# A two-layer latent-attention kernel: small loads moved forward, weight folds moved into the waits of norms, copies halved and doubled by DMA

## The chip, the cores and the metric

The kernel runs on 1 core of one Trainium2 chip, as one program. The metric is device time in microseconds (us) of that core, the median of several executions. The engines are PE (TensorE; PEld is its weight load), DVE (VectorE), ACT (ScalarE), POOL (GpSimd) and SP (SyncE, which here issues every transfer). SBUF is the on-chip memory, PSUM the memory that PE writes, in 8 banks of 512 f32 columns.

## The reference, cut

`x` is (1, 64, 256), the context `ctx_512` is (1, 6272, 64). Six residual steps follow each other, each on a layer norm of `x`:

```python
x = x + _L0_xattn_ref(_layernorm(x), ctx_512, ...)  # a: 16 heads, causal: sees 64 context rows
x = x + _L0_attn_ref(_layernorm(x), ...)            # b: gated projection 256 -> 2 x 512 -> 256, softmax(-dt)
x = x + _L0_ffn_ref(_layernorm(x), ...)             # c: 8 experts of 256, two with low-rank terms
x = x + _L1_xattn_ref(_layernorm(x), ctx_512, ...)  # d: the long one, below
x = x + _L1_attn_ref(_layernorm(x), ...)            # e: 32 heads over 64 rows
x = x + _L1_ffn_ref(_layernorm(x), ...)             # f: 32 experts, top 8

# d: S = 64 queries, H = 16 heads, 6272 context rows of 64
q_big = rope(einsum('bshk,hkq->bshq', (x @ Wq.T).reshape(1, 64, 16, 128), w_kc_q))
kv_r  = rope(kv_c)
q_r   = einsum('bshq,hqr->bhsr', q_big, W_qr)
k_r   = einsum('bld,hdr->bhlr', kv_r, W_kr)
attn  = softmax(einsum('bhsr,bhlr->bhsl', q_r, k_r))
ctx_c = einsum('bhsl,bld->bhsd', attn, kv_r)
out   = einsum('bhsd,hkd->bhsk', ctx_c, w_kc_kv) -> (64, 16 * 128) @ Wo.T
```

## The kernel before, in words

Each engine has one list of instructions in a fixed order (a Python function per engine), and semaphores (`ev(name)`) order the engines; every place in a list is chosen by hand. Matrices keep 64 rows of `x`. The stages run as a, b, c, d, e, f.

Stage d is rewritten. The two key weights are multiplied into the query side beforehand (`fold_keys`, four groups, PE 1201; ACT copies them to `x_qk`), so that the roped context itself serves as keys and values. The output weights are folded likewise: `fold_output(n)` (PE 1349, four groups of four heads) multiplies `x_kckv` into `x_wo`, and ACT's `output_weights(n)` (578) writes the result over `x_wo`, four copies for each group: both halves of 64 partitions get the same data.

The context has 49 tiles of 128 rows, in 13 key groups of 4 tiles (the last has one). `turn_keys(n)` (PE 1300) transposes a group into PSUM bank n % 2; ACT's `keys_high(n)` copies the high part, `keys_twice(n)` copies that again into the other tile, DVE's `keys_low(n)` (915) takes the rest. A group waits until the group two before it is split, since they share a bank.

The queries of the first 8 heads: `first_queries` (x_wq), ACT's `queries_back`, `wide_part` (x_kcq), DVE's `rotate`, `last_queries`, then a high and a low part (`queries_high`, `queries_low`). The other 8 heads' queries (`first_query`, `wide_query`, line by line) are woven into the first maxima. 128 columns of queries make 4 blocks for 8 heads.

Then for each block and key slice `max_scores` (PE 1435) and `maximum` (DVE 972), 20 of them before the first unit starts; `largest(0)`, `max_row(0)` (PE 1445) and `shift(0)` put the row maxima into the scores. Three units follow (8 heads and 20 tiles; the same heads and 29 tiles; the other heads and 49 tiles): scores, `exp_scores` (ACT), `weigh` (PE 1469), sums of the probabilities on POOL and DVE; the maxima of the next unit run inside the present one. `output(u)` (PE 1485) reads `x_wo` in the third unit.

A norm is a chain DVE, POOL (a power, `norm_scale`), DVE, PE (`turn_x`, a transpose), DVE (`turned_twice`). While PE waits, `keep_warm(n, b)` (1136) puts n bf16 matmuls of 512 columns into bank b; the counts stand in `W`.

SP issues the loads in the order of its list (366); all are on one queue. The second stage waits for `b` (dt broadcast to 128 partitions, columns, temp) on DVE (835) and for `bw` (1.5 MB) on PE (1239); `fold_keys` waits for `wr` (1.0 MB), `fold_output` for `wo` (2.5 MB), `first_queries` for `wq` (2 MB), `wide_part` for `kcq` (1.5 MB). POOL multiplies the context by its cosines in two parts (456), between the powers of the first and the second norm.

## Time and profile before

| | us |
|---|---|
| median of 3 runs (287.71 to 290.94) | 289.16 |
| the profiled execution | 289.6 |
| its span, first to last instruction | 287.5 |
| PE busy (93% of the span) | 266.9 |
| DVE busy (60%) | 171.3 |
| ACT busy (37%) | 106.5 |
| POOL busy (31%) | 88.1 |
| mean granted clock of TensorE, of full speed | 0.947 |

Busy times are those of the profiled execution. A matmul's end is modelled, since matmuls are pipelined. The granted clock is the share of full speed (2.4 GHz) that the throttle gave to PE: 0.50 is 1.2 GHz. Idle time is put down to what released the engine from its wait; where several were awaited, to the one that came last. Idle time of an engine that is not the bottleneck costs nothing.

### The profile page before, as it was taken

Reading aid. Unit: us, or ns where it says so; the run is one execution under the profiler, and the core shown is the slowest. Engines: PE = TensorE matmul, PEld = TensorE weight load, DVE = VectorE, ACT = ScalarE, POOL = GpSimd, SP = SyncE. Lnnn points to the kernel's source line nnn. Section 1 sums busy time; section 2 is a strip of 40 time slices with the busy share of each in tenths; the row PEclk is TensorE's granted clock in tenths of the full one; section 3 lists DMA queues with packets and bytes.
Section 4 is the critical chain, followed back from the end, with each engine's and each line's share of the span. In section 5 each row is a group of like instructions: output and inputs, shape, how many; then the busy total and the mean of one; then the engine's idle time right before and its main releaser. Section 6 shows DMA issues by size and latency. Waiting matters only on the chain.

```text
span 287.5 us, 3870 instructions
## 1 busy us (share of the span) xinstructions
PE 266.9 (93%) x1445; PEld 153.4 (53%) x1445; DVE 171.3 (60%) x361; ACT 106.5 (37%) x198; POOL 88.1 (31%) x77
## 2 busy tenths in 40 slices
PE   8999999798768979999999999999999999999995
PEld 2448635596547755654456654365544435535442
DVE  2649574532347866586688988454574575573542
ACT  2232345323951562444333443452525540020410
POOL 1450000000000096386977778442514200000000
PEclk9999999955859977999999999999999999999999
DMA  6999999600000000008999000000000007000000
GB/s 193 390 369 409 430 423 431 258 0 1 0 2 0 0 2 0 1 0 278 399 259 220 8 0 0 0 3 0 0 1 2 0 0 284 19 0 0 2 0 9
DMA packets 7089, 31.59 MB, mean 110 GB/s; under 512 B 1184, under 2 KB 1632, under 8 KB 5664
## 3 DMA queue, kind: packets, MB, share of 16 engines
q1 hardware_dynamic: 7072, 31.36, 30.2%
q8 instruction: 11, 0.18, 0.3%
q14 instruction: 6, 0.05, 0.1%
HBM read 31.29 MB, written 0.07 MB: 109 GB/s over the span
## 4 chain that ended last, share of the span: by engine, by line
PE 75%; DVE 13%; ACT 4%; DMA 3%; SPq 2%; issue 1%; POOL 0%; DVEq 0%
PE ps L1474 17%; PE ps L1442 8%; PE ps L1460 8%; DVE key_max L980 6%; PE ps L1466 6%; PE ps L1140 4%; PE ps L1612 4%; DMA vec<-temp 3%; PE ps L1288 2%; SPq L369 2%; PE ps L1371 2%; PE ps L1630 2%; PE ps L1495 2%; PE ps L1380 2%; PE ps L1207 2%; ACT x_wo L585 2%
## 5 line engine op out<-in xcount | busy, mean ns | idle before, releaser
L476 POOL TENSOR_TENSOR den_pool<-den_pool,probs 128x512 f32<-128x512 f32 x53 | 68.8, 1298 | 47.7 <-ACT probs L659 43.5
L659 ACT ACTIVATE probs<-ps 128x512 f32<-128x512 f32 x98 | 54.2, 600 | 76.3 <-PE ps L1466 71.0
L980 DVE TENSOR_REDUCE key_max<-ps 128x1 f32<-128x484 f32 (+2 forms) x104 | 61.2, 650 | 19.3 <-PE ps L1442 19.1
L1474 PE MATMUL ps<-probs,kv 128*64 128x512 f32 x196 | 49.3, 611 | 0.9 <-ACT probs L659 0.9
L1442 PE MATMUL ps<-keys,q_hh 128*128 128x484 f32 (+2 forms) x104 | 41.5, 443 | 3.4 <-DVE key_max L980 3.2
L1460 PE MATMUL ps<-q_hh,keys 128*128 128x512 f32 x98 | 40.7, 420 | 0.2 <-ACT probs L659 0.2
L1466 PE MATMUL ps<-q_lm,keys 66*128 66x512 f32 x98 | 39.5, 406 | 0.0
L997 DVE TENSOR_TENSOR ps<-ps,probs 128x512 f32<-128x512 f32 x34 | 23.8, 700 | 21.0 <-ACT probs L659 19.0
L1140 PE MATMUL ps<-warm_data 128*128 128x512 bf16 x114 | 31.5, 411 | 1.1 <-DVE warm_data L824 1.1
L1442 PEld LDWEIGHTS ps<-keys,q_hh 128*128 128x128 f32 x104 | 20.2, 202 | 18.6 <-DVE key_max L980 15.1
L1460 PEld LDWEIGHTS ps<-q_hh,keys 128*128 128x128 f32 x98 | 18.6, 190 | 18.8 <-issue 13.0
L444 POOL TENSOR_TENSOR vec<-vec,cst 64x1 f32<-64x1 f32 (+1 forms) x6 | 3.4, 569 | 72.6 <-DVE vec L701 67.8
L1474 PEld LDWEIGHTS ps<-probs,kv 128*64 128x64 f32 x196 | 12.0, 138 | 22.6 <-ACT probs L659 11.9
L919 DVE TENSOR_TENSOR keys<-ps,keys 64x512 fp32r<-64x512 f32 (+1 forms) x13 | 8.4, 652 | 22.9 <-ACT keys L568 22.8
L1466 PEld LDWEIGHTS ps<-q_lm,keys 66*128 66x128 f32 x98 | 19.1, 195 | 2.8 <-DVE q_lm L1025 0.5
L1140 PEld LDWEIGHTS ps<-warm_data 128*128 128x128 bf16 x114 | 10.8, 104 | 14.7 <-issue 5.7
L1306 PE MATMUL ps<-cst,kv 128*66 128x128 f32 x49 | 9.2, 323 | 3.9 <-DVE keys L919 3.9
L568 ACT ACTIVATE keys<-ps 66x512 fp32r<-66x512 f32 (+1 forms) x13 | 7.3, 562 | 14.7 <-PE ps L1306 14.7
L1612 PE MATMUL ps<-l_gu,xT 128*64 128x384 f32 x64 | 10.9, 489 | 0.0
L585 ACT ACTIVATE x_wo<-ps 64x512 f32<-64x512 f32 x16 | 9.4, 590 | 1.9 <-PE ps L1354 1.6
L480 POOL CAST q_lm<-q_lm 64x512 fp32r<-64x512 f32 x1 | 0.6, 602 | 27.8 <-DVE q_lm L951 27.8
L1306 PEld LDWEIGHTS ps<-cst,kv 128*66 128x66 f32 x49 | 6.0, 139 | 5.6 <-issue 5.2
(240 smaller groups left out, 314.0 us busy)
## 6 DMA issues: line engine op xcount, KB each, us to landing
l_gu<-c_gu SPq DMA_DIRECT2D x2, 2048.0 KB, 16.5
l_gu<-f_gu SPq DMA_DIRECT2D x1, 3072.0 KB, 11.8
l_gu<-f_gu SPq DMA_DIRECT2D x1, 2112.0 KB, 7.9
...
```

What stands on the lines that cost most here:

```text
L476: pool.tensor_tensor(acc, acc, probs[:, (UNIT_BASE[u] + t) % PROBS, :], ALU.add).then_inc(ev(done), 1)
L585: act.activation(heads[half * L:half * L + L, :, e, :], src, ACT.Copy).then_inc(ev("wo_fold"), 1)
L659: act.activation(probs[:, n % PROBS, :], bank(SCORE_BANK[n % 3], GQ), ACT.Exp).then_inc(ev("probs"), 1)
L980: dve.tensor_reduce(key_max[:, UNIT_GROUP[u], j, k:k + 1], bank(MAX_BANK[n % 3], b - a), AX, ALU.max).then_inc(ev("key_max"), 1)
L997: dve.tensor_tensor(dst, acc, probs[:, (UNIT_BASE[u] + t) % PROBS, :], ALU.add).then_inc(ev(done), 1)
L1140: pe.matmul(bank(b), warm_data[:, :], warm_data[:, :].unsqueeze(1).broadcast_to([P, BANK // P, P]), start=True, stop=True)
L1306: ins = pe.transpose(bank(n % 2, P, (t % 4) * P, rows=slice(0, L + 2)), kv[:, t, :], ident)
L1442: pe.matmul(bank(MAX_BANK[n % 3], b - a), q_hh[:, g * GQ + j * P:g * GQ + (j + 1) * P], keys[:, a:b], start=True, stop=True).then_inc(ev(" ...
L1460: pe.matmul(bank(SCORE_BANK[n % 3], GQ), keys[:, at_k:at_k + P], q_hh[:, g * GQ:(g + 1) * GQ], start=True, stop=False)
L1466: pe.matmul(bank(SCORE_BANK[n % 3], GQ), keys1[0:L + 2, at_k:at_k + P], low_queries(u)[0:L + 2, :], start=False, stop=True).then_inc(ev("s ...
L1474: pe.matmul(bank(ACC_BANK[u], GQ, rows=slice((t % 2) * L, (t % 2) * L + L)), kv[:, UNIT_FIRST[u] + t, 0:L], probs[:, (UNIT_BASE[u] + t) % ...
L1612: ins = pe.matmul(bank(2 + u % 4, 4 * F_I, rows=slice(e * S, e * S + S)), xT[:, d, 0, :], l1_gu[:, d, 2 * u + e, :], start=(d == 0), stop= ...
```

## The change

- SP: the `b` loads go ahead of the context and rope loads; `wr` ahead of `bw`; `wo` ahead of `wq` and `kcq`. A new wait for all folds, and two transfers (`wo_twice`, 512 KB each) that copy one half of `x_wo` to the other.
- `fold_keys(0)` moves from behind the b projection ahead of the second norm's turn; its copy on ACT ahead of the sigmoids. The 16 warm matmuls there become 4 before and 6 after it.
- Stage c: the transposes of the first two products (`turn_c(0)`) stand ahead of the last gate-up pair; the second half's copy is split between ACT and DVE; `turn_keys(1)` moves behind the sum.
- Fourth norm: `fold_output(0)`, `fold_output(1)` and key groups 1 and 2 in PE's wait (before: groups 2 and 3). `W["d_norm"]` stays 5; two warm matmuls follow the turn.
- Each fold is copied by two ACT instructions instead of four. The third fold stands between the wide queries and the last queries, the fourth behind the last maxima, with its copies between exponentials of the first unit.
- Key groups 9 to 12 are turned and split between the first 8 maxima; DVE splits group 7 and 8 last before them.

```diff
--- before.py
+++ after.py
@@ -99,13 +99,14 @@
...
 C_SUM_BANK = 6
+MID_BANK, MID_AT = (2, 2, 3, 4), (0, 256, 0, 0)
...
 Q_BANK = (2, 4)
-FOLD_BANK = (4, 6, 1, 2)
-FOLD_OPS = 4
+FOLD_BANK = (4, 3, 6, 4)
+FOLD_OPS = 2
@@ -177,12 +178,12 @@
-W = dict(start=9, xT=3, a_xT=2, a_softmax=8, a_probs=2, a_o=2, a_oT=2, b_norm=16, b_gate=1, c_norm=2,
-         max=0, q_high=5, d_norm=5, max_row=1, e_norm=16, e_xT=2, e_softmax=14, e_probs=1, e_o=2, e_oT=2, f_norm=11)
+W = dict(start=9, xT=3, a_xT=2, a_softmax=8, a_probs=2, a_o=2, a_oT=2, a_out=4, b_norm=6, b_gate=1, c_norm=2,
+         max=0, q_high=2, d_norm=5, max_row=1, e_norm=16, e_xT=2, e_softmax=14, e_probs=1, e_o=2, e_oT=2, f_norm=11)
 LOADS = dict(x=1, cst=1, actx=1, awkv=1, awq=1, awo=1, b=3, bw=2, cgu_first=1, lora=3, cgu=1, cdown=1, ctx0=1, ctx1=1,
-             rope0=1, rope1=1, wr=2, wo=2, wq=1, kcq=1, fwr=1, ebias=2, ew=2, fgu=2, fgu_late=1, fdown=6)
+             rope0=1, rope1=1, wr=2, wo=2, wo_twice=2, wq=1, kcq=1, fwr=1, ebias=2, ew=2, fgu=2, fgu_late=1, fdown=6)
@@ -373,18 +374,18 @@
...
             load("awkv", a_wkv[:, :], dram["a_wkv"])
+            load("b", dt_row[:, :], dram["dt"].partition_broadcast(P))
+            load("b", columns, dram["columns"])
+            load("b", temp, dram["temp"].partition_broadcast(P))
...
                     load("awo", a_wo[:, :, :], dram["a_wo"])
-            load("b", dt_row[:, :], dram["dt"].partition_broadcast(P))
-            load("b", columns, dram["columns"])
-            load("b", temp, dram["temp"].partition_broadcast(P))
+            load("wr", x_wqr[:, :, :], dram["x_wqr"])
+            load("wr", x_wkr[:, :, :], dram["x_wkr"])
...
             load("bw", b_wout[:, :, :], dram["b_wout"])
-            load("wr", x_wqr[:, :, :], dram["x_wqr"])
-            load("wr", x_wkr[:, :, :], dram["x_wkr"])
@@ -394,16 +395,21 @@
...
             load("cdown", l0_down[:, :, :, :], dram["c_down"])
+            load("wo", x_kckv[:, :, :], dram["x_kckv"])
+            load("wo", x_wo[:, :, :], dram["x_wo"])
...
             load("kcq", x_kcq[:, :, :], dram["x_kcq"])
-            load("wo", x_kckv[:, :, :], dram["x_kckv"])
-            load("wo", x_wo[:, :, :], dram["x_wo"])
...
+            sp.wait_ge(ev("wo_fold"), X_H // 4 * FOLD_OPS)
+            folded = x_wo[:, :, :].rearrange("p (n e) d -> p n e d", e=2)
+            for e in range(2):
+                load("wo_twice", folded[(1 - e) * L:(2 - e) * L, :, e, :], folded[e * L:e * L + L, :, e, :])
@@ -532,16 +538,21 @@
+            def keys_folded(n):
+                act.wait_ge(ev("qk_fold_psum"), n + 1)
+                act.activation(x_qk[:, n // 2, 8 * (n % 2):8 * (n % 2) + 8, :],
+                               bank(QK_BANK[n], rows=slice(0, X_HALF)).rearrange("p (h d) -> p h d", h=8),
+                               ACT.Copy).then_inc(ev("qk_fold"), 1)
+            keys_folded(0)
...
                 act.activation(b_sig[:, hs, :], b_clip[:, hs, :], ACT.Sigmoid).then_inc(ev("b_sigmoid"), 1)
...
+            for n in range(1, 4):
+                keys_folded(n)
@@ -561,6 +572,10 @@
...
                 act.activation(c_mid[:, j, :], bank(2 + j, C_F), ACT.Silu).then_inc(ev("c_silu"), 1)
+                if j == 2:
+                    act.wait_ge(ev("c_midT_psum"), 1)
+                    act.activation(c_midT[:, 0:2, :, :], bank(MID_BANK[0]).rearrange("p (j f q) -> p j f q", j=2, f=2),
+                                   ACT.Copy).then_inc(ev("c_midT"), 1)
@@ -581,8 +596,7 @@
...
                     src = bank(FOLD_BANK[n], rows=slice(e * L, e * L + L)).rearrange("p (c d) -> p c d", c=2)
-                    for half in range(2):
-                        act.activation(heads[half * L:half * L + L, :, e, :], src, ACT.Copy).then_inc(ev("wo_fold"), 1)
+                    act.activation(heads[e * L:e * L + L, :, e, :], src, ACT.Copy).then_inc(ev("wo_fold"), 1)
@@ -601,49 +615,31 @@
-            def mid_turned(n):
-                act.wait_ge(ev("c_midT_psum"), n + 1)
-                act.activation(c_midT[:, 2 * n:2 * n + 2, :, :],
-                               bank(2 + n).rearrange("p (j f q) -> p j f q", j=2, f=2),
-                               ACT.Copy).then_inc(ev("c_midT"), 1)
-            mid_turned(0)
-            keys_high(0)
-            mid_turned(1)
+            act.wait_ge(ev("c_midT_psum"), 2)
+            act.activation(c_midT[:, 2, :, :], bank(MID_BANK[2], 2 * P, MID_AT[2]).rearrange("p (f q) -> p f q", f=2),
+                           ACT.Copy).then_inc(ev("c_midT"), 1)
...
             act.activation(lora_m[:, :], bank(7, S), ACT.Copy).then_inc(ev("lora_m"), 1)
-            keys_high(1)
-            keys_twice(0)
-            keys_twice(1)
-            for n in range(2, 5):
+            for n in range(KGROUPS):
...
                 keys_twice(n)
+                if n in (1, 2):
+                    output_weights(n - 1)
+                if n == 2:
+                    queries_back(0)
                 if n == 3:
-                    queries_back(0)
-            keys_high(5)
-            queries_back(1)
-            keys_twice(5)
-            keys_high(6)
-            keys_twice(6)
-            output_weights(0)
-            keys_high(7)
-            keys_twice(7)
-            output_weights(1)
-            for n in range(8, KGROUPS):
-                keys_high(n)
-                keys_twice(n)
-                if n == 8:
+                    queries_back(1)
+                if n == 5:
+                    output_weights(2)
+                if n == 6:
...
             queries_back(2)
-            output_weights(2)
...
                                ACT.Copy).then_inc(ev("q_wide"), 1)
-            output_weights(3)
@@ -661,6 +657,8 @@
...
                     exp_scores(u, t)
+                    if u == 0 and t == 2:
+                        output_weights(3)
@@ -909,6 +907,9 @@
...
                                          ALU.mult, ALU.mult).then_inc(ev("c_mid"), 1)
+            dve.wait_ge(ev("c_midT_psum"), 2)
+            dve.tensor_copy(c_midT[:, 3, :, :], bank(MID_BANK[3], 2 * P, MID_AT[3]).rearrange(
+                "p (f q) -> p f q", f=2)).then_inc(ev("c_midT_dve"), 1)
@@ -921,7 +922,6 @@
...
             keys_low(0)
-            keys_low(1)
@@ -952,21 +952,20 @@
-            norm("d", res[:, :], nrm[:, :], lambda: keys_low(2))
+            norm("d", res[:, :], nrm[:, :], lambda: keys_low(1))
+            turned_twice("d", 5)
+            keys_low(2)
             keys_low(3)
-            turned_twice("d", 5)
+            rotate(0)
             keys_low(4)
-            rotate(0)
+            rotate(1)
...
             keys_low(6)
-            rotate(1)
-            keys_low(7)
-            keys_low(8)
...
             queries_low(0, q_lm0[0:L, :])
-            for n in range(9, KGROUPS):
-                keys_low(n)
+            keys_low(7)
+            keys_low(8)
@@ -1041,6 +1040,8 @@
...
                 maximum(0, m)
+                if m < GH and m % 2:
+                    keys_low(9 + m // 2)
@@ -1232,6 +1233,8 @@
+            keep_warm(W["a_out"], 0)
+            fold_keys(0)
@@ -1247,7 +1250,6 @@
-            fold_keys(0)
@@ -1267,6 +1269,14 @@
...
+            def turn_c(n):
+                for j in range(2 * n, 2 * n + 2):
+                    pe.wait_ge(ev("c_mid"), j + 1)
+                    for f in range(2):
+                        ins = pe.transpose(bank(MID_BANK[j], P, MID_AT[j] + f * P), c_mid[:, j, f * P:(f + 1) * P], ident)
+                ins.then_inc(ev("c_midT_psum"), 1)
@@ -1296,6 +1306,8 @@
...
                 ins.then_inc(ev("c_gu"), 1)
+                if j == 2:
+                    turn_c(0)
@@ -1309,37 +1321,28 @@
-            def turn_c(n):
-                pe.wait_ge(ev("c_mid"), 2 * n + 2)
...
-            turn_c(0)
+            def down_c(j):
+                for f in range(2):
+                    for e in range(2):
+                        pe.matmul(bank(C_SUM_BANK, D, rows=slice(e * S, e * S + S)), c_midT[:, j, f, e * S:e * S + S],
+                                  l0_down[:, f, 2 * j + e, :], start=(j + f == 0), stop=False)
+            loaded(pe, "cdown")
+            pe.wait_ge(ev("c_midT"), 1)
+            down_c(0)
+            down_c(1)
+            turn_c(1)
             turn_keys(0)
-            loaded(pe, "cdown")
-            down_c(0)
-            turn_c(1)
-            turn_keys(1)
...
             ins.then_inc(ev("lora_m_psum"), 1)
-            down_c(1)
+            down_c(2)
+            pe.wait_ge(ev("c_midT_dve"), 1)
+            down_c(3)
@@ -1355,12 +1358,15 @@
+            turn_keys(1)
+            loaded(pe, "wo")
+            fold_output(0)
             turn_keys(2)
-            turn_keys(3)
-            keep_warm(W["d_norm"], 4)
...
-            turn_x("d", nrm, "d", 5, warm=(0, 7))
+            fold_output(1)
+            keep_warm(W["d_norm"], 7)
...
+            turn_x("d", nrm, "d", 5, warm=(2, 7))
@@ -1409,26 +1415,23 @@
...
             first_queries(QHK_BANK[0], range(0, GH // 2)).then_inc(ev("qhk_psum"), 1)
-            turn_keys(4)
+            turn_keys(3)
...
             first_queries(QHK_BANK[1], range(GH // 2, GH)).then_inc(ev("qhk_psum"), 1)
+            turn_keys(4)
+            pe.wait_ge(ev("wo_fold"), 2 * FOLD_OPS)
+            wide_part(1)
             turn_keys(5)
-            wide_part(1)
-            turn_keys(6)
-            loaded(pe, "wo")
-            fold_output(0)
+            fold_output(2)
...
             last_queries(0, range(0, GH // 2))
-            turn_keys(7)
-            fold_output(1)
-            turn_keys(8)
+            turn_keys(6)
...
             last_queries(0, range(GH // 2, GH)).then_inc(ev("q_psum"), 1)
-            turn_keys(9)
-            turn_keys(10)
-            turn_keys(11)
-            pe.wait_ge(ev("wo_fold"), 2 * FOLD_OPS)
+            turn_keys(7)
+            turn_keys(8)
+            pe.wait_ge(ev("wo_fold"), 3 * FOLD_OPS)
@@ -1485,6 +1488,7 @@
...
                 g = UNIT_GROUP[u]
+                loaded(pe, "wo_twice")
@@ -1502,26 +1506,21 @@
...
                 max_scores(0, m)
-                if m == 2:
-                    turn_keys(KGROUPS - 1)
...
                     first_query(GH + m)
-                elif m == GH:
-                    pe.wait_ge(ev("keys_low"), KGROUPS)
-                    fold_output(2)
-                elif m <= 2 * GH:
-                    wide_query(m - 1)
-                elif m == 2 * GH + 1:
-                    pe.wait_ge(ev("q_low"), 1)
-                    fold_output(3)
+                    if m % 2:
+                        turn_keys(9 + m // 2)
+                elif m < 2 * GH:
+                    if m == GH:
+                        pe.wait_ge(ev("keys_low"), KGROUPS)
+                    wide_query(m)
             pe.wait_ge(ev("q_wide"), 2)
+            fold_output(3)
...
             for t in range(3):
-                pe.wait_ge(ev("wo_fold"), min(3 + t, 4) * FOLD_OPS)
...
             pe.wait_ge(ev("q_shift"), 1)
-            pe.wait_ge(ev("wo_fold"), X_H // 2 - 1)
@@ -1540,6 +1539,7 @@
...
                     if u == 0 and k == QUERIES_STEP:
+                        pe.wait_ge(ev("wo_fold"), 4 * FOLD_OPS)
```

## Rows read from the trace of the kernel before

**Rows 1.** Windows by stage: us, busy per engine (instructions), granted clock, DMA share, GB/s

```profile
22.00:33.00 11.00, 11.00 (x106) 9.71 (x106) 8.09 (x18) 2.61 (x5) 0.64 (x2) 1.00 1.03 415
...
51.50:55.20 3.70, 1.89 (x12) 0.90 (x10) 3.34 (x8) 2.33 (x4) 0.54 (x1) 1.00 0.84 333
55.20:70.00 14.80, 13.83 (x76) 12.78 (x76) 3.54 (x8) 2.98 (x6) 0.00 (x0) 0.54 0.02 7
70.00:83.00 13.00, 9.06 (x70) 6.45 (x70) 6.61 (x13) 10.98 (x19) 0.60 (x1) 0.76 0.01 1
83.00:104.00 21.00, 17.94 (x113) 13.38 (x111) 14.43 (x27) 9.45 (x16) 3.85 (x4) 0.90 0.00 0
104.00:125.00 21.00, 20.50 (x96) 13.02 (x97) 13.62 (x25) 8.32 (x15) 13.64 (x12) 0.84 0.01 1
```

**Rows 2.** Windows of half a microsecond, same columns

```profile
56.00:56.50 0.50, 0.50 (x6) 0.50 (x5) 0.00 (x0) 0.00 (x0) 0.00 (x0) 0.78 0.20 49
```

**Rows 3.** Timeline, PE: start, us, engine, line, operation, [idle before <- releaser]

```profile
53.96 0.33 PE L1150 MATMUL ps<-cst,nrm 64*128 64x64 f32 x2 [0.90 <-DVE nrm L705]
...
55.22 2.68 PE L1371 MATMUL ps<-xT,x_wq 128*128 128x64 f32 x16 [0.93 <-DVE xT L749]
...
79.63 0.60 PE L1306 MATMUL ps<-cst,kv 128*66 128x128 f32 x4 [2.23 <-DVE keys L919]
...
89.16 0.50 PE L1442 MATMUL ps<-keys,q_hh 128*128 128x512 f32 x1 [1.01 <-DVE key_max L980]
...
102.97 0.43 PE L1451 MATMUL ps<-ident_r,q_max_pad 128*66 128x128 f32 x4 [2.05 <-DVE q_max_pad L1011]
```

**Rows 4.** Timeline, ACT and DVE from the output weights to the maxima

```profile
72.11 2.44 ACT L585 ACTIVATE x_wo<-ps 64x512 f32<-64x512 f32 x4 [0.66 <-PE ps L1354]
...
88.09 0.28 DVE L919 TENSOR_TENSOR keys<-ps,keys 64x128 fp32r<-64x128 f32 x1 [3.77 <-ACT keys L568]
...
89.61 4.26 DVE L980 TENSOR_REDUCE key_max<-ps 128x1 f32<-128x512 f32 x7
```

**Rows 5.** Timeline, second norm and its stage (SPq: the issue of a transfer)

```profile
10.41 0.49 SPq L369 DMA_DIRECT2D x_wkr<-x_wkr  x1
...
15.65 3.10 POOL L456 TENSOR_TENSOR kv<-ctx_sb,rope_sb 128x1536 f32<-128x1536 f32 x1 [1.26 <-DMA rope_sb<-rope]
...
17.02 3.63 PE L1140 MATMUL ps<-warm_data 128*128 128x512 bf16 x16
...
17.60 0.69 DVE L836 TENSOR_REDUCE vec<-dt_row 128x1 f32<-128x512 f32 x1 [1.65 <-DMA vec<-temp]
...
19.66 0.70 POOL L444 TENSOR_TENSOR vec<-vec,cst 64x2 f32<-64x2 f32 x1 [0.90 <-DVE vec L713]
...
21.94 3.65 PEld L1245 LDWEIGHTS ps<-xT,b_win 128*128 128x128 f32 x32 [0.49 <-DMA b_wout<-b_wout]
...
26.85 0.43 DVE L865 TENSOR_TENSOR b_z<-b_z,b_sig 128x256 f32<-128x256 f32 x1
...
28.55 1.94 PE L1255 MATMUL ps<-b_wout,b_z 128*64 128x256 f32 x8
```

**Rows 6.** Transfers: tile, engine, count, KB, us from issue to landing

```profile
x_wkr<-x_wkr SPq DMA_DIRECT2D x1, 256.0 KB, 13.6
```

**Rows 7.** Chain that ended last: start us, us, engine, tile, line

```profile
25.72 2.57 PE ps L1207 x32
...
51.03 0.43 DVE res L817
...
93.03 1.01 PE ps L1354 x8
...
114.17 2.01 PE ps L1407 x32
```

**Rows 8.** Timeline, PE, third stage

```profile
45.00 1.95 PE L1327 MATMUL ps<-l_down,c_midT 128*64 128x256 f32 x16 [0.34 <-ACT c_midT L607]
```

**Rows 9.** Costliest groups: count | busy us, mean ns | idle before, releaser

```profile
L919 DVE TENSOR_TENSOR keys<-ps,keys 64x512 fp32r<-64x512 f32 (+1 forms) x13 | 8.4, 652 | 22.9 <-ACT keys L568 22.8
```

17 lines of the change are left out of this document (removed).

## The prediction, as it was put on record

> **What bounds the kernel now.** The median is 289.16 us. The profiled execution took 289.6 us, of which its span is 287.5 and 2.1 lie around it; the sum below is made against 289.6, which stands 0.4 above the median.
>
> I read the stretches first [rows 1]. PE is busy nearly everywhere, so busy shares say little; the column to look at is the granted clock. It is 1.00 until 55.2 and then 0.54, 0.76, 0.90 and 0.84. With two levels, 2.4 and 1.2 GHz, a mean of 0.54 over 14.8 us is 13.6 us at the lower one; the next rows give 6.2, 4.2 and 6.7 us. In 55.2:70 PE and its weight loads are busy almost all the time (13.83 and 12.78 us), at half speed. So this stretch has time to give back although hardly anything in it waits.
>
> Next, when the clock falls and what PE did before. It falls in 56.0:56.5 [rows 2]. The timeline [rows 3] shows two waits of PE just before, in the fourth norm: 0.90 us for the normed input and 0.93 us for its transposed copy. The other two falls (the means of 70:83 and 104:125) follow a wait of 2.23 us for split keys and one of 2.05 us for the query maxima. Behind a wait of 1.01 us at 89.16 I see none: the low time of 83:104 fits the end of the second fall.
>
> Then the other engines from the first queries (55.22) to the row maxima (102.97), 47.75 us [rows 3]. ACT is busy 10.98 of 13.0 us in 70:83 [rows 1], with blocks of four copies of folded output weights, 2.44 us each [rows 4]; they delay the key copies that DVE and then PE wait for. DVE begins its 20 maxima at 88.4 only, 3.77 us of which it waits for the last key group, since all splits stand ahead of them [rows 4]. The maxima run at 0.61 each (7 in 4.26).
>
> Last, the first stages [rows 5]: DVE waits 1.65 us for the three small loads of the second norm's stage (the last, temp, releases it at 17.60).
>
> **The change part by part.**
>
> *dt first.* DVE's reduction can start 1.65 earlier; the residual add behind it then waits for the product that PE ends just ahead of 17.02, so 1.1 us are freed at most (reduction and reciprocal end near 18.3 now). The price: the rope loads land later by what the three loads take, 0.6 (256 KB at the 415 GB/s of rows 1) to 2.1 (from the rope product's release near 15.5 to 17.6). POOL's second rope product, 3.10 us from 15.65, stands ahead of the power of the second norm on POOL's queue; it would end at 19.4 to 20.8 instead of 18.75, and the power, now at 19.66, would follow it. So of the 1.1 nothing is sure; what hides a loss is the next edit.
>
> *Fold weights ahead of the b weights.* PE waits for both b weights before its projection, which now starts at 21.94. The wr weights (1.0 MB) were last of this batch and landed at 10.41 + 13.6 = 24.0 [rows 5, 6]. With the same bytes in another order the b weights are last, so the projection starts at about 24.05: +2.1. The wr weights now have 1.5 MB less ahead, 3.8 us at 415 GB/s, and land at 20.2. PE, free at 17.0, does 4 warm matmuls (16 took 3.63 [rows 5]: 0.9), waits 2.2 us, does the first fold (16 of 32 in 2.57, so 1.3 [rows 7]), 6 warm ones (1.4) and the turn with its copy (1.26, as from 53.96 to 55.22): 24.1, together with the loads. POOL's lateness (power by 20.8, then 2.3 to the projection, as now from 19.66 to 21.94) is covered. Behind the projection one fold is left instead of two. The gate ends 1.6 us after the projection (27.28 against 25.72 [rows 5, 7]), which covers that fold. The out product starts at 24.05 + 3.75 + 1.6 + 0.1 = 29.5, against 28.55: **+0.9**.
>
> Here the landings follow the order of issue. The Trainium skill, "DMA: Bandwidth & Descriptors", section "Queues, rings and completion order", says that completion is not first in, first out for an issuing engine. If the fold weights landed with the whole batch, at 24.0, PE's fold, warm matmuls, turn and copy would follow that, the out product would be some 3.9 later, and the sum would come to 279.6 instead of 275.7; I stay with the order of the rows.
>
> *The early wait and the clock.* The 2.2 us that PE waits for the fold weights are as long as waits behind which the clock fell [rows 3]. No row shows a wait here. From below 0: the clock may hold. From above 8: half of some 16 us, the length of the first low stretch (13.6 and part of 6.2). Nine 512-column warm matmuls follow within this stage, and behind the second fall the clock is back within the 4.2 low us of 83:104, so I take **+2.0**, nearer the lower end.
>
> *The third stage.* Half of the transposed products is turned before the last gate-up pair. This takes out PE's 0.34 us wait [rows 8] and moves one key group (about 0.5) behind the sum: **-0.8**. DVE's new copy of a quarter goes ahead of its two rope sums, which only later keys need; by the count of its work they end before the sum is ready. From 0 to -1.2.
>
> *The fourth norm.* Now 4.2 us from the sum (51.03 [rows 7]) to the first queries (55.22). In between PE gets two key groups (0.5 each), two output folds (1.01 each at full clock [rows 7]) and its 5 warm matmuls (1.1): 4.1. From the turn to the first query 1.26 as now: 5.4, **+1.2**. The norm itself (2.9) runs beside it. PE's waits shrink from 1.8 to about 0.5 us, so the clock holds. It rests on the output weights having landed: the queue runs dry near 55.5 (333 and then 7 GB/s [rows 1]); with the query weights (2.0 and 1.5 MB) now behind, they land 8.8 us before that, near 47, and are needed at 51. The query weights land near 52 and 55.5 and are needed at 56.4 and 58.8. All covered, by 3 us at least.
>
> *First queries to row maxima, at full clock.* PE: two query blocks (the projection's shape, 32 in 3.65), two wide ones (at the key folds' pace, 2.57), the last queries (32 in 2.01), one output fold (1.01), six key groups (0.55, from 0.60 with its tail [rows 3]: 3.3), so 12.5; the queries are done at 11.6, before the last two key groups. ACT's copy 0.6, DVE's second copy 0.6, one split and two key splits at 0.68 (13 at a mean of 0.652, one of 0.28 [rows 4, 9]): DVE begins maxima at about 15. Then 20 at 0.61 and four late key splits between them (three at 0.68, one at 0.28): 14.5, and 0.95 to the row maxima as now. That is 30.5; I add 1.0 for handovers between engines, mainly PE's wait in the middle of the maxima until DVE has split the last keys. 31.5 instead of 47.75: **-16.2**. In it are the two folds moved out, half of ACT's copies gone, and the low clock. From -9 (below) to -17.2.
>
> *Copies doubled by DMA.* The trace has no copy from SBUF to SBUF. From below nothing, from above the 13.6 us of a load in a backlog [rows 6]. The doubled weights are read by the output products of the third unit, some 90 us after the last fold is copied: nothing, either way. SP's wait stands ahead of waits that end later. Without that cover it would be the whole transfer.
>
> *First unit.* PE now has its last output fold beside the last two maxima, so its wait before the row maxima falls from 2.05 to about 0.8 and the clock should hold; 6.7 us at half clock are gone. DVE's 32 maxima run beside them, and two ACT copies (1.2) now stand ahead of the fourth exponential. From 0 to -2.4; I take **-1.0**.
>
> Sum: +0.9 +2.0 -0.8 +1.2 -16.2 -1.0 = -13.9; 289.6 - 13.9 = 275.7, and 275.3 against the median. I predict 275.5.
>
> **Rivals.**
>
> *The clock falls behind the fourth norm all the same* (a handover I have not seen). For it: the query blocks are bound by weight loads and the clock stayed low for 13.6 us of them. Against: the projection in 22:33 has the same shape and keeps 1.00. The price is 6.8 (half of 13.6) to 12.5; 8.5 gives 284. The Trainium skill, "Perfetto Trace Analysis", section "Identifying the Most-Contended Engine", judges TensorE's headroom by the weight loads' busy share; 12.78 of 14.8 us [rows 1] would leave 2 us in that stretch instead of 6.8, which gives this rival's time or a worse one. I trust the clock column.
>
> *The early fall lasts*, because projection and folds keep the clock low as the query blocks did: 8 to 9 instead of 2, 282. For it: the same shapes.
>
> *A new wait in the maxima*: PE waits 1.6 us for the last keys and the clock falls there; half clock makes PE slower than DVE for some 5 us: +4, 279.5.
>
> *Slower.* The early fall is not made good before the fourth stage: PE at half clock from 22 to 56 and on. It costs half of 34 us, 17, instead of 2, and takes part of the fourth stage's gain: 294. It decides once more than 32 us run low (twice the 15.9 that the rest brings). Against: the third stage's gate-up matmuls, all 512 columns wide, come first.
>
> *Nothing happens*: two of these together, 287 to 291.
>
> **How the numbers follow.** The sum as it stands 0.62 (271 to 279), new wait 0.07, fourth norm 0.12, early fall lasting 0.08, nothing 0.06, slower 0.05. About 1% (2.9 us) is what a measurement can tell from no change: faster than 286.3 holds the first four, 0.88 with the few that spill over taken off; within 1% 0.07; slower 0.05. Low end: early fall and handovers unspent and the first unit's full gain, 271, less 1 for the fourth stage's own error. High end: into the fourth-norm rival. 270 to 284.5 leaves out some 2 in 10.
>
> **What would show it.** Right: out product at 29 to 32; clock 1.00 from the sum to the maxima; first queries near 57 to 59; row maxima some 13 us earlier; output products unchanged. Wrong: fold or query weights that PE waits long for; a mean near 0.5 behind the fourth norm; more than 1 us of PE waiting on ACT's key copies.

## The result, and the profile after

The changed kernel takes 275.52 us (median of 4, 274.63 to 277.30) where the kernel before took 288.86 beside it (median of 4): a ratio of 0.954, interval 0.947 to 0.961. The profiled execution took 274.63 us, its span is 272.8, its mean granted clock 0.987 (0.947 before). The forecast was 275.5. Executions of the kernel before spread from 281 to 292 us with their mean clock (the four here from 287.7 to 290.9); between the quicker executions of both kernels alone, beside after_again below, the ratio is 0.969 (0.963 to 0.975).

Where the time went, by milestones of the two spans. Each milestone is the start of a row: PE's out product (30.84 below), DVE's add of the third stage's sum (52.11), PE's first queries (57.27) and PE's turn of the row maxima (88.74).

| stretch | before, us | after, us | difference | forecast |
|---|---|---|---|---|
| start to the second stage's out product | 28.55 | 30.84 | +2.3 | +2.9 (0.9 + 2.0) |
| out product to the third stage's sum | 22.48 | 21.27 | -1.2 | -0.8 |
| sum to first queries | 4.19 | 5.16 | +1.0 | +1.2 |
| first queries to row maxima | 47.75 | 31.47 | -16.3 | -16.2 |
| row maxima to the end | 184.53 | 184.06 | -0.5 | -1.0 |

The windows by stage of the changed kernel answer [rows 1] (us, busy per engine, granted clock, DMA share, GB/s; PE first, then PEld, DVE, ACT, POOL):

```profile
18.00:24.00 6.00, 4.09 (x22) 2.15 (x22) 0.89 (x4) 1.20 (x2) 3.16 (x2) 0.78 1.04 421
24.00:33.00 9.00, 9.00 (x66) 7.00 (x66) 7.49 (x16) 1.43 (x3) 0.00 (x0) 0.95 1.01 411
57.00:70.00 13.00, 12.67 (x129) 11.11 (x128) 7.90 (x19) 7.65 (x15) 0.00 (x0) 1.00 0.01 2
70.00:88.00 18.00, 15.58 (x110) 12.15 (x108) 17.41 (x29) 9.28 (x16) 2.43 (x3) 1.00 0.00 1
88.00:110.00 22.00, 20.62 (x108) 12.05 (x108) 15.43 (x30) 9.23 (x16) 16.96 (x15) 1.00 0.21 49
170.00:230.00 60.00, 59.31 (x270) 29.33 (x267) 33.80 (x60) 24.14 (x49) 15.84 (x13) 0.97 0.10 37
```

Behind the fourth norm (57:70) the clock is 1.00, and PE does 129 matmuls in 13.0 us where it did 76 in 14.8 [rows 1]. The weight loads' share of the time is as it was, 0.85 against 0.86. The Trainium skill, "Perfetto Trace Analysis", section "Identifying the Most-Contended Engine", judges the headroom of TensorE by that share and by MFU, the arithmetic done as a share of the peak. Here the share alone said nothing of a stretch that ran at half clock, and the clock column did. In 70:88 it is DVE that is full, 17.41 of 18.0. Two low places are left: 18:24, with its end in 24:33, and inside 170:230 one late fall.

The timeline answers [rows 3] and [rows 4]:

```profile
19.91 1.57 PE L1208 MATMUL ps<-x_wkr,x_wqr 64*96 64x64 f32 x16 [2.13 <-DMA x_wkr<-x_wkr]
...
30.84 1.94 PE L1257 MATMUL ps<-b_wout,b_z 128*64 128x256 f32 x8
...
52.11 0.42 DVE L815 TENSOR_TENSOR res<-ps,res 64x256 f32<-64x256 f32 x1 [0.37 <-PE ps L1349]
...
57.27 1.97 PE L1377 MATMUL ps<-xT,x_wq 128*128 128x64 f32 x16
...
72.46 1.29 DVE L979 TENSOR_REDUCE key_max<-ps 128x1 f32<-128x512 f32 x2
...
73.78 0.68 DVE L920 TENSOR_TENSOR keys<-ps,keys 64x512 fp32r<-64x512 f32 x1
...
79.89 0.28 DVE L920 TENSOR_TENSOR keys<-ps,keys 64x128 fp32r<-64x128 f32 x1
...
80.23 0.55 PE L1403 MATMUL ps<-qhk,x_kcq 128*96 128x64 f32 x4 [1.72 <-DVE keys L920]
...
81.11 6.68 DVE L979 TENSOR_REDUCE key_max<-ps 128x1 f32<-128x512 f32 x11 [0.21 <-PE ps L1445]
...
88.74 0.43 PE L1454 MATMUL ps<-ident_r,q_max_pad 128*66 128x128 f32 x4 [1.17 <-DVE q_max_pad L1010]
```

DVE begins its maxima at 72.46 instead of 88.41 and has the late splits between them (73.78 to 79.89). PE waits 2.13 us for the fold weights, 1.72 in the middle of the maxima, 1.17 ahead of the row maxima (2.05 before).

### The profile page after: what moved, and what is told of

Same layout as the page of the kernel before. It is cut to its first block, busy times and chain, and to the rows that moved or that the text cites. A ratio compares the mean times of both kernels' runs of the same rounds, so it can differ in the third digit from the quotient of the medians.

```text
span 272.8 us, 3853 instructions
## 1 busy us (share of the span) xinstructions
PE 257.1 (94%) x1438; PEld 143.7 (53%) x1438; DVE 171.9 (63%) x362; ACT 101.7 (37%) x190; POOL 88.1 (32%) x77
## 4 chain that ended last, share of the span: by engine, by line
PE 73%; DVE 17%; DMA 4%; SPq 3%; ACT 2%; issue 1%; DVEq 0%
PE ps L1477 17%; DVE key_max L979 11%; PE ps L1463 8%; PE ps L1469 6%; PE ps L1141 5%; PE ps L1445 5%; PE ps L1612 4%; DMA x_wkr<-x_wkr 4%; SPq L370 3%; PE ps L1499 3%; PE ps L1298 3%; PE ps L1630 2%; PE ps L1208 2%; PE ps L1377 1%; PE ps L1248 1%; DVE keys L920 1%
## 5 line engine op out<-in xcount | busy, mean ns | idle before, releaser
L1445 PE MATMUL ps<-keys,q_hh 128*128 128x484 f32 (+2 forms) x104 | 40.1, 424 | 2.8 <-DVE key_max L979 2.2
L1469 PE MATMUL ps<-q_lm,keys 66*128 66x512 f32 x98 | 38.5, 396 | 0.0
L1141 PE MATMUL ps<-warm_data 128*128 128x512 bf16 x107 | 30.4, 414 | 1.1 <-DVE warm_data L822 1.1
L1445 PEld LDWEIGHTS ps<-keys,q_hh 128*128 128x128 f32 x104 | 18.9, 189 | 18.8 <-DVE key_max L979 16.3
L1469 PEld LDWEIGHTS ps<-q_lm,keys 66*128 66x128 f32 x98 | 18.5, 189 | 2.8 <-DVE q_lm L1024 0.5
L1141 PEld LDWEIGHTS ps<-warm_data 128*128 128x128 bf16 x107 | 9.9, 105 | 14.1 <-issue 6.6
L462 POOL TENSOR_TENSOR kv<-ctx_sb,rope_sb 128x1600 f32<-128x1600 f32 (+1 forms) x2 | 6.3, 3154 | 8.9 <-DMA rope_sb<-rope 8.9
L516 ACT ACTIVATE sc_e<-sc_e 128x512 f32<-128x512 f32 x2 | 1.3, 629 | 19.4 <-DVE sc_e L798 19.4
L1126 DVE SCALAR_TENSOR_TENSOR f_mid<-f_mid,vec,ps 128x96 f32<-128x96 f32 x16 | 4.3, 311 | 6.5 <-ACT f_mid L690 6.4
L590 ACT ACTIVATE keys<-keys 64x512 fp32r<-64x512 f32 (+1 forms) x13 | 7.9, 606 | 0.4
## 6 DMA issues: line engine op xcount, KB each, us to landing
l_gu<-c_gu SPq DMA_DIRECT2D x2, 2048.0 KB, 15.2
```

Of the source, the lines that this page charges most:

```text
L1141: pe.matmul(bank(b), warm_data[:, :], warm_data[:, :].unsqueeze(1).broadcast_to([P, BANK // P, P]), start=True, stop=True)
L1445: pe.matmul(bank(MAX_BANK[n % 3], b - a), q_hh[:, g * GQ + j * P:g * GQ + (j + 1) * P], keys[:, a:b], start=True, stop=True).then_inc(ev(" ...
L1469: pe.matmul(bank(SCORE_BANK[n % 3], GQ), keys1[0:L + 2, at_k:at_k + P], low_queries(u)[0:L + 2, :], start=False, stop=True).then_inc(ev("s ...
```

## The experiments

Each kernel was timed beside executions of the kernel before, and each execution lists its mean granted clock. I compare medians, clocks and stretches of the traces. The experiments ran on four chips; the quickest execution of before took 281.2 to 281.4 us on each. The last column moves each kernel's mean time to a clock of 1.00 along a line through 46 executions of before (44 beside the experiments and the two profiled ones): 2.05 us for each 0.01 of mean clock, and they lie within 0.6 us of it, root mean square. That the other kernels follow a line of the same slope is taken, not shown; it matters most for the low clocks, keys_ahead above all.

| kernel | executions | median us (lowest to highest) | mean clock | at clock 1.00 |
|---|---|---|---|---|
| before | 46 | 287.1 (281.2 to 291.8) | 0.966 | 278.9 |
| changed (both times) | 10 | 275.5 (273.1 to 278.1) | 0.984 | 272.4 |
| warm_before | 4 | 283.6 (281.9 to 283.8) | 0.978 | 278.6 |
| before_held | 6 | 279.5 (279.2 to 281.9) | 0.993 | 278.6 |
| old_first | 6 | 272.7 (272.2 to 274.7) | 0.992 | 271.3 |
| early_warm | 6 | 274.0 (272.9 to 275.6) | 0.994 | 272.9 |
| old_weights | 6 | 278.2 (272.9 to 284.3) | 0.975 | 273.6 |
| no_norm_warm | 6 | 273.5 (271.2 to 277.1) | 0.988 | 271.3 |
| keys_ahead | 4 | 282.9 (277.1 to 288.2) | 0.968 | 276.2 |
| folds_late | 4 | 275.5 (274.4 to 278.9) | 0.989 | 273.9 |
| four_copies | 6 | 278.4 (277.1 to 282.3) | 0.983 | 275.4 |
| combined | 6 | 270.4 (269.6 to 271.8) | 0.998 | 270.2 |

### The clock or the order?

The theory: much of the -16.2 is a clock that fell behind PE's waits. The rival: it is the new order, and the clock follows from it.

**warm_before** adds eight filling matmuls to the fourth norm of the kernel before.

```diff
-            keep_warm(W["d_norm"], 4)
+            keep_warm(W["d_norm"] + 4, 4)
...
-            turn_x("d", nrm, "d", 5, warm=(0, 7))
+            turn_x("d", nrm, "d", 5, warm=(4, 7))
```

> The kernel before, with nine filling matmuls instead of five ahead of the fourth norm's turn and four behind it; all else, the order too, is that of before. Theory (the third and largest term of the sum was a clock that fell behind PE's waits in the fourth norm; the changed kernel earns it by filling those waits): the granted clock stays at 1.00 from 51 to 73 us, the stretch from the first queries to the row maxima falls from 47.75 us to about 40, the row maxima's wait and the folds behind it stay (a later fall at 86 may stay too), total 279 to 283 us, ratio 0.965 to 0.98. Rival (the new order of the folds, the halved copies and the late keys earn the term, the clock is a by-product): the stretch stays above 45 us and the total above 286.

The clock held from 50 to 70 and the stretch fell to 41.3 us, which is beyond the rival; the median, 283.6, is 0.6 above the theory's range. But beside it five of eleven executions of the unchanged kernel took 281.4 to 283.9 as well, and against these five alone warm_before gains nothing; its trace still fell behind a wait of 2.99 us for split keys (0.81 over 70:88). One profile had shown me one case of several, so I profiled the kernel before once more.

**before_again**

> The kernel before, unchanged, once more with its trace, since its executions beside the first four experiments lay between 281.4 and 291.8 us. Theory (the fall of the clock behind the fourth norm happens in most executions and not in all; the order of the work costs the rest): an execution near 281 to 284 us has a granted clock above 0.95 in 57 to 70 us and takes 39.5 to 42 us from the first queries to the row maxima where the profile of before took 47.75; the changed kernel's 31.5 is then 6 to 8 of clock and 8 to 10 of order. Rival (the quick executions gain in the first unit, 104 to 125 us, or in the last stages): the stretch stays above 46 us.

It took 284.75 us, clock 0.97. Timeline and windows of half a microsecond:

```profile
54.44 0.34 PE L1150 MATMUL ps<-cst,nrm 64*128 64x64 f32 x2 [0.90 <-DVE nrm L705]
...
55.70 3.61 PE L1371 MATMUL ps<-xT,x_wq 128*128 128x64 f32 x16 [0.93 <-DVE xT L749]
...
76.58 1.04 PE L1306 MATMUL ps<-cst,kv 128*66 128x128 f32 x4 [3.00 <-DVE keys L919]
...
99.49 0.43 PE L1451 MATMUL ps<-ident_r,q_max_pad 128*66 128x128 f32 x4 [2.05 <-DVE q_max_pad L1011]
```

```profile
55.50:56.00 0.50, 0.30 (x2) 0.33 (x2) 0.06 (x1) 0.00 (x0) 0.00 (x0) 0.74 0.19 67
56.00:56.50 0.50, 0.50 (x4) 0.50 (x4) 0.00 (x0) 0.00 (x0) 0.00 (x0) 0.50 0.07 23
62.00:62.50 0.50, 0.50 (x6) 0.50 (x5) 0.00 (x0) 0.00 (x0) 0.00 (x0) 0.50 0.00 0
62.50:63.00 0.50, 0.50 (x7) 0.50 (x5) 0.29 (x1) 0.00 (x0) 0.00 (x0) 0.93 0.00 0
```

The waits in the norm are those of [rows 3], 0.90 and 0.93; but here the clock is low from 55.8 to 62.5 only, not for 13.6 us. The stretch took 43.8 us, between the two cases of the expectation: this execution, too, fell behind the norm, and once more behind the wait of 3.00 at 76.58. A quick execution of before, the theory's case, was not caught in a trace.

**before_held** fills the two long waits for split keys as well.

```diff
+            keep_warm(12, 7)
             turn_keys(10)
+            keep_warm(6, 7)
             turn_keys(11)
```

> The kernel before, with filling matmuls in the waits of the fourth norm (nine and four instead of five and none) and in the two waits for split keys (twelve and six, in waits of 3.0 and 1.7 us at full clock); the order of the work is that of before. Theory (a line through the executions of before, each with its mean clock, ends at 278.7 us at a clock of 1.00; what is left to the changed kernel, 272 by its own line, is order): clock 1.00 from 50 to 90 us in the trace, 38.5 to 40 us from the first queries to the row maxima, all executions between 278 and 282.5 with a clock of 0.98 or more. Rival (the order itself keeps PE waiting so that the clock falls wherever it is not covered, and order and clock can't be told apart): executions up to 288 remain, stretch above 43.

```profile
57.00:70.00 13.00, 11.92 (x121) 9.75 (x120) 7.08 (x16) 8.51 (x16) 0.00 (x0) 1.00 0.01 2
70.00:88.00 18.00, 16.17 (x107) 11.55 (x106) 12.12 (x21) 10.11 (x19) 0.60 (x1) 1.00 0.00 1
88.00:110.00 22.00, 19.86 (x112) 12.22 (x112) 14.75 (x28) 10.61 (x17) 14.96 (x13) 0.92 0.00 0
```

```profile
54.99 1.97 PE L1371 MATMUL ps<-xT,x_wq 128*128 128x64 f32 x16
...
72.95 0.60 PE L1306 MATMUL ps<-cst,kv 128*66 128x128 f32 x4 [0.41 <-DVE keys L919]
...
93.85 0.43 PE L1453 MATMUL ps<-ident_r,q_max_pad 128*66 128x128 f32 x4 [2.06 <-DVE q_max_pad L1011]
```

Clock 1.00 from 50 to 88; 38.9 us from the first queries (54.99) to the row maxima (93.85); six executions within 279.2 to 281.9. All as the theory had it. So of the 16.3 us between the two profiles **8.9 were clock** (47.75 to 38.86), and filling matmuls alone give them back; **7.4 are order** (38.86 to 31.47). For the whole kernel the lines at clock 1.00 say much the same: 278.6 with the old order, 272.4 with the new, 6.2 apart; this holds the other stages too, where the new order loses some and gains some.

### What in the order earns it?

**keys_ahead** splits groups 9 to 12 ahead of the maxima, as before.

```diff
-            keys_low(7)
-            keys_low(8)
+            for n in range(7, KGROUPS):
+                keys_low(n)
...
-                if m < GH and m % 2:
-                    keys_low(9 + m // 2)
```

> The changed kernel with the key groups 9 to 12 split ahead of the maxima again, as before; all else as changed. Theory (the late keys are worth what DVE waited for the last groups): DVE's first maximum at 76.5 to 77.5 us instead of 72.5, the 20 maxima without a break, row maxima 1.5 to 2.5 us later than 31.5 us behind the first queries, total about 2 us more. Rival (DVE has the same twenty maxima and four splits to do in either order, and is busy 17.4 of 18 us in the stretch): row maxima within 0.5 us.

```profile
74.23 1.20 PE L1316 MATMUL ps<-cst,kv 128*66 128x128 f32 x8 [1.71 <-DVE keys L920]
...
83.57 0.80 PE L1443 MATMUL ps<-keys,q_hh 128*128 128x512 f32 x1 [1.41 <-DVE key_max L979]
...
101.75 0.43 PE L1452 MATMUL ps<-ident_r,q_max_pad 128*66 128x128 f32 x4 [1.17 <-DVE q_max_pad L1010]
```

At clock 1.00 it is 3.8 us slower than the changed kernel (276.2 against 272.4), and the two executions at a clock of 0.994 are as far apart (277.1 against 273.4): the direction of the theory, more than its size, and the rival is out. In the trace the waits of 1.71 and 1.41 us come with a clock of 0.65 over 70:88, and the row maxima are 42.2 us behind the first queries.

**four_copies** has ACT copy each fold four times again, with no doubling by DMA.

```diff
-                    act.activation(heads[e * L:e * L + L, :, e, :], src, ACT.Copy)...
+                    for half in range(2):
+                        act.activation(heads[half * L:half * L + L, :, e, :], src, ACT.Copy)...
```

> The changed kernel with the folded output weights copied four times by ACT for each fold, as before, and no doubling by DMA. Theory (the copies delay the key copies that DVE and PE wait for): the copies of the first three folds are 1.2 us longer each, row maxima 32.5 to 34 us behind the first queries instead of 31.5, total 1 to 2.5 us more. Rival (ACT is busy 9.3 of 18 us there and has room; the transfers, too, hide): 31.5 within 0.5, and the total is that of the changed kernel.

```profile
71.06 2.42 ACT L596 ACTIVATE x_wo<-ps 64x512 f32<-64x512 f32 x4
...
74.13 0.69 DVE L917 TENSOR_TENSOR keys<-ps,keys 64x512 fp32r<-64x512 f32 x1 [1.75 <-ACT keys L579]
```

Four copies of one fold take 2.42 us of ACT, and DVE waits 1.75 for the key copy behind them. The row maxima came 34.8 us behind the first queries, +3.3 on the first profile. But in this trace the clock fell behind the 1.72 us wait for the last keys, which ends at 85.5; against after_again (below), where it fell there too and which took 33.1, it is +1.7. So the stretch is the theory's, and the total, +3.0 at clock 1.00, is more than its 1 to 2.5. ACT's mean share (9.3 of 18) hid that its order matters. The two transfers that replace the copies land 5.4 us after issue, near 99, and nothing waits for them.

**folds_late** takes the two folds out of the norm again and moves the first three folds behind the queries, with nine filling matmuls in the norm in place of five.

```diff
-            fold_output(0)
             turn_keys(2)
-            fold_output(1)
-            keep_warm(W["d_norm"], 7)
+            keep_warm(W["d_norm"] + 4, 7)
```

> The changed kernel with the first three output folds moved out of the fourth norm and behind the queries, one place later each, and nine filling matmuls in the norm in place of five, so that the clock is held without them. Theory (two folds out of the stretch are worth their length, 1.0 us of PE each, and their copies on ACT, which delay keys): first queries at the same distance from the sum within 0.5 us, row maxima 33 to 34.5 us behind the first queries instead of 31.5, total 2 to 3 us more. Rival (DVE bounds the stretch, and the folds hide beside the maxima wherever they stand; their worth in the norm is the clock alone): 31.5 within 0.5.

The first queries came 3.9 us behind the sum instead of 5.2, the row maxima 35.7 behind them, with a fall behind the 1.72 us wait at 80 (0.91 over 70:88); at clock 1.00 it is 1.5 us slower in the total. Neither theory nor rival is met in the stretch: the norm gives back 1.3, the stretch loses 4.2. Against after_again's 33.1, with the same fall, 2.6 of the 4.2 are the folds' place and 1.6 the clock (an estimate). The total lies below the theory's 2 to 3. The three parts, 3.8, 3.0 and 1.5, sum to 8.3, where the stretch gained 7.4 and the whole kernel 6.2; they need not add.

### The first stage

**old_first** puts the whole first stage back.

```diff
-            load("b", dt_row[:, :], dram["dt"].partition_broadcast(P))
...
-            keep_warm(W["a_out"], 0)
-            fold_keys(0)
             keep_warm(W["b_norm"], 0)
...
+            fold_keys(0)
             fold_keys(1)
```

> The changed kernel with the first stage put back as before: dt's loads behind the rope tables, the output projection's weights ahead of the key weights, the first fold behind the projection, 16 filling matmuls in the second norm. Theory (this part of the change was a loss: a queue made longer ahead of the norm, and a wait of 2.13 us for the key weights behind which the clock falls): output product of the second stage back at 28.5 us instead of 30.8, all later milestones 1.5 to 2.3 us earlier, total 272.5 to 274.5 where the changed kernel has 275.5 (ratio to before 0.945 instead of 0.954). Rival (the first stage's loss is given back later, since the third stage needs weights that land at a fixed time): the sum of the third stage stays at 52.1 us, and the total is the changed kernel's.

272.7 us, to be held against the changed kernel timed once more, **after_again**:

> The changed kernel, unchanged, timed on one chip with the experiments on it. Theory: median 274.5 to 276.5, with the clock low for about 3 us behind the wait for the key weights in most executions, so that undoing the first stage (272.7) gains 2 to 3 us. Rival (the first stage's loss was that of one profile): median 272.5 to 273.5, and nothing is to be had there.

275.3 (273.1 to 278.1). So this part of the change costs 2.6 us, of which 1.1 is left at clock 1.00 (272.4 against 271.3); the rest is clock. In old_first's profiled execution the first loads landed late (its out product at 31.0), so that trace doesn't show it; its five other executions took 272.2 to 273.0, and combined, below, with the same first stage, has its out product at 28.95. The trace of after_again shows the clock's share in its windows:

```profile
18.00:24.00 6.00, 4.38 (x23) 2.87 (x22) 1.57 (x7) 1.97 (x3) 3.45 (x2) 0.72 1.04 421
24.00:33.00 9.00, 9.00 (x59) 6.77 (x58) 6.30 (x14) 1.42 (x3) 0.00 (x0) 0.80 1.01 410
70.00:88.00 18.00, 16.11 (x118) 13.82 (x118) 15.02 (x24) 8.64 (x16) 0.60 (x1) 0.91 0.00 1
```

The clock is 0.72 and 0.80 where the first profile had 0.78 and 0.95, some 7 us at half clock where the expectation had about 3, and the out product starts at 32.6 instead of 30.8. In 70:88, too, it fell, behind the same 1.72 us wait of PE that left the first profile's clock alone; row maxima 33.1 behind the first queries instead of 31.5.

The early fall is not certain either. In folds_late, whose first stage is the changed kernel's, PE waited 1.53 us for the fold weights and the clock stayed at 1.00 from 18 to 33:

```profile
20.24 1.57 PE L1208 MATMUL ps<-x_wkr,x_wqr 64*96 64x64 f32 x16 [1.53 <-DMA x_wkr<-x_wkr]
...
24.25 3.76 PE L1248 MATMUL ps<-xT,b_win 128*128 128x64 f32 x32
```

From the fold to the projection that is 4.0 us at full clock. The first profile took 5.4, after_again 6.7, no_norm_warm 5.1, keys_ahead 7.0 and four_copies 6.9, all with a fall behind this wait.

**early_warm** fills the wait for the fold weights.

```diff
-...a_o=2, a_oT=2, a_out=4, b_norm=6...
+...a_o=2, a_oT=2, a_out=14, b_norm=6...
```

> The changed kernel with 14 filling matmuls instead of 4 between the first stage's output product and the first fold, so that PE works while it waits for the key weights. Theory (of the 2.3 us that the second stage loses, about 1.3 are the clock that falls behind that wait, 21 to 24.6 us): no wait above 1 us there, granted clock 1.00 from 18 to 30 us, projection at about 24.1 instead of 25.3, total about 274.2. Rival (the fold itself sits late, since its weights land at 19.9 us; the fall only slows matmuls that filled a wait for the norm anyway): projection stays at 25.3 within 0.3, total unchanged.

```profile
24.92 3.79 PE L1248 MATMUL ps<-xT,b_win 128*128 128x64 f32 x32 [1.05 <-DMA b_wout<-b_wout]
...
79.83 0.90 PE L1403 MATMUL ps<-qhk,x_kcq 128*96 128x64 f32 x4 [1.72 <-DVE keys L920]
...
91.41 0.43 PE L1454 MATMUL ps<-ident_r,q_max_pad 128*66 128x128 f32 x4 [1.18 <-DVE q_max_pad L1010]
```

Clock 1.00 from 14 to 57, yet the projection starts at 24.92 (theory 24.1, rival 25.3): here the b weights landed at 24.9 (issued at 10.42, 14.5 later), where in the first profile they landed at 23.7 (10.37 and 13.3) and PE, at a low clock, came last. PE waited 1.05 us for them and was ready at 23.9, as the theory has it, so the late landing hid the gain in this trace. The median, 1.5 lower, is the theory's, though the ranges overlap; at clock 1.00 nothing is left of it (272.9 against 272.4). This trace fell at the wait of 1.72 instead (row maxima 34.5 behind the first queries).

**old_weights** keeps dt first and puts the weights' order and the fold back.

> The changed kernel with the order of the weights and the place of the first fold as before; the loads of dt, columns and temp stay first. Theory (of the first stage's 2.3 us, what dt's move costs is POOL's rope product, which ends later and holds up the norm's power: 20.5 instead of 19.7): output product at 29.2 to 29.4 instead of 28.5 (with all of the first stage as before) and 30.8 (as changed), total 273 to 274. Rival (dt first frees DVE by 1.1 us and the norm with it): output product at 27.5 to 28.3.

```profile
19.26 3.09 POOL L462 TENSOR_TENSOR kv<-ctx_sb,rope_sb 128x1536 f32<-128x1536 f32 x1 [1.24 <-DMA rope_sb<-rope]
...
22.31 0.70 POOL L450 TENSOR_TENSOR vec<-vec,cst 64x2 f32<-64x2 f32 x1
...
23.51 0.33 PE L1149 MATMUL ps<-cst,nrm 64*128 64x64 f32 x2 [2.22 <-DVE nrm L712]
```

```profile
24.00:33.00 9.00, 9.00 (x42) 8.34 (x41) 5.14 (x13) 0.83 (x2) 0.00 (x0) 0.50 1.03 415
33.00:44.00 11.00, 11.00 (x71) 8.00 (x71) 3.71 (x8) 2.30 (x4) 0.64 (x2) 0.64 1.02 427
```

Three executions took 272.9 to 274.7 us, as the theory has it; three took 281.8 to 284.3. The trace is of the latter: POOL's second rope product ends at 22.35, the norm's power follows, PE waits 2.22 us ahead of the turn, and the clock is 0.50 to 33 and 0.64 to 44; the out product starts at 37.1 instead of 28.5. In this execution the first loads landed late as well (POOL's first rope product at 14.79 instead of 12.90). So dt first has a price, and in the changed kernel the fold in that norm covers it: no_norm_warm, whose first loads landed as late (14.50), has its out product at 32.3.

### The norm, and the parts put together

**no_norm_warm** leaves out the filling matmuls around the fourth norm's turn (five ahead, two behind).

> The changed kernel without the filling matmuls around the fourth norm's turn (five ahead and two behind); the two folds in the norm stay. Theory (the folds alone keep PE busy enough; the five matmuls run 1.2 us past the moment when the norm's result is there): turn 1.0 to 1.3 us earlier, first queries at about 56.1 instead of 57.3, clock still 1.00 from 57 to 88 us, total about 274.4. Rival (PE then waits 1 us or more ahead of the turn and again behind it, and the clock falls as it did before the change): 0.50 to 0.80 in 57 to 73 us, row maxima 6 to 8 us later, total 280 to 283.

The first queries came 3.97 us behind the sum (from 53.57 to 57.54; 5.16 in the first profile), with clock 1.00 over 57:70. The theory holds, the rival doesn't. The rest of the trace had its own falls (0.91 over 70:88, behind the 1.72 us wait).

**combined** is old_first and no_norm_warm, and fills the wait for the last keys:

```diff
                     if m == GH:
+                        keep_warm(6, 3)
                         pe.wait_ge(ev("keys_low"), KGROUPS)
```

> The changed kernel with the first stage as before, without the filling matmuls around the fourth norm's turn, and with six filling matmuls in the wait for the last split keys, in the middle of the first maxima. Theory (first stage 2.3, norm 1.2, and the falls behind PE's waits of 2.1 and 1.7 us, which come in some executions and not in others): output product at 28.5, first queries 4.0 behind the sum, row maxima 31.5 behind the first queries, clock 1.00 throughout but for a fall behind the row maxima, median 270.5 to 272, spread under 2 us. Rival (less work in the norm lets the clock fall behind it): stretch from the first queries above 34 us, total 274 or more.

```profile
57.00:70.00 13.00, 12.87 (x128) 11.27 (x128) 9.87 (x21) 8.95 (x17) 0.61 (x1) 1.00 0.01 2
70.00:88.00 18.00, 16.11 (x106) 11.79 (x106) 15.98 (x30) 7.25 (x13) 4.64 (x5) 1.00 0.00 1
88.00:110.00 22.00, 21.40 (x110) 12.68 (x109) 16.10 (x29) 10.04 (x19) 16.12 (x14) 1.00 0.21 48
```

```profile
77.36 0.55 PE L1399 MATMUL ps<-qhk,x_kcq 128*96 128x64 f32 x4 [0.41 <-DVE keys L918]
...
85.86 0.43 PE L1450 MATMUL ps<-ident_r,q_max_pad 128*66 128x128 f32 x4 [1.18 <-DVE q_max_pad L1008]
```

270.4 us, all six within 2.1 of each other, none below a clock of 0.994; against the 287.2 of before beside it, 16.8 us. The out product came 0.45 later than the theory had it, the other milestones within 0.2. It beats both kernels. The wait of 1.72 is 0.41, and the clock stays.

## Why the prediction was right, step by step

*What bounded the kernel*: right in kind. Half clock behind the fourth norm was the largest single thing, 6.4 us by warm_before (47.75 to 41.32), or 8.9 with the fall behind the key waits (before_held). But I took one execution's clock for the kernel's. At 0.947 it was among the lowest: 16 of the 44 executions of before beside the experiments took under 284 us. From a mean execution the same steps would have given a gain some 4 us smaller (an estimate): at the 46 executions' mean, 285.9, the change is worth 10.2 (6.5 order, 3.7 clock), not 14. That the four executions of before in the result all took 287.7 or more, as only 17 of the 44 did, and so gave a gain of 13.3, is luck. The time of the changed kernel rests less on it, since it was counted from rows at full clock.

*dt first*: the bounds held. POOL's second rope product came at 17.42 instead of 15.65 and ended at 20.5 (forecast 19.4 to 20.8), and the power at 20.47 was covered by the fold. old_weights shows what that cover was worth: 4.8 us at the out product against no_norm_warm (37.1 and 32.3), whose first loads landed about as late, and 8.6 against 28.5.

*Fold weights first*: the key weights landed at 19.9 (forecast 20.2), the b weights at 23.7 (24.05). The queue was read rightly. The Trainium skill, "DMA: Bandwidth & Descriptors", section "Queues, rings and completion order", says that completion is not first in, first out for an issuing engine. The prediction's other case, both landing near 24, did not come: they landed 3.8 us apart, as issued.

*The early wait and the clock*: it fell, as taken. The mis-sized term is this one: +2.0 for 1.3 in the first profile (projection at 25.33 where 24.05 was worked out at full clock). In after_again it was 2.7 (26.85, where the same steps from fold weights at 20.18 give 24.1). Over the six traces that have this wait it was 0 (folds_late) to 3.0 (keys_ahead), counted from the fold on; +2.0 was a fair middle of something that varies from one execution to the next.

*Third stage*: -1.2, the low end of -1.2 to 0. From out product to sum it is 21.27 us in nine of the ten traces of kernels with this part; the tenth, old_weights, enters at half clock and takes 23.1.

*Fourth norm*: +1.0 for +1.2. It didn't have to be: by no_norm_warm, 1.2 us there are filling matmuls that run past the norm's result. The output weights landed at 48.2 (forecast near 47) and were used at 52.6.

*First queries to row maxima*: 31.47 for 31.5. Counting the work at full clock from rows of the same shapes gave the end point, and its steps hold too: DVE's first maximum stood 15.2 behind the first queries (about 15), the maxima with the late splits took 15.3 (14.5, and 1.0 for handovers), the row maxima 0.95. The difference of 16.2 hid how much of it was a chance of the clock. That this one trace kept its clock behind the 1.72 us wait was luck: the four traces that fell there and differ little otherwise took 33.0 to 34.5 (after_again, no_norm_warm, early_warm, old_weights).

*Doubling by DMA*: nothing, as forecast.

*First unit*: -0.5 for -1.0, by two things of which one was in no term. The wait before the row maxima fell to 1.17 and the clock held behind it in all ten traces of kernels made from the changed one; it fell in all four of kernels made from before. From the row maxima to the end those four took 183.1 (before_again and before_held, 3.4 us at half clock there) and 184.4 to 184.5 (warm_before and before, 6.7 to 6.9); five of the ten took 182.3 to 182.5; by that step (an estimate) all of these 2.1 us are clock. So the mechanism was right and worth twice what I took. In the other five, the first profile among them, most of it went again in a late fall:

```profile
222.57 3.51 PE L1499 MATMUL ps<-x_wo,ctx_un 128*64 128x256 f32 x16
```

At full clock these 16 output products take 1.95. I had named no late fall.

*The rivals*: the clock behind the fourth norm (57:70) held at 1.00 in all twelve traces of kernels that put folds or more filling matmuls into the norm, and fell in both without. The new wait in the maxima is real, 1.72 us in each trace of the changed kernel, and I had its price too high (4 against 1.6 to 3.1) and its chance far too low (0.07): of the eight traces with this wait the clock fell behind it in six (after_again, early_warm, no_norm_warm, folds_late, four_copies, old_weights), not in the first profile or in old_first. The slower rival's mechanism, a stage lost to an early fall, came true for old_weights.
